# Attention entered without a barrier, and LayerNorm and context work moved between engines, in a four-block transformer kernel

## The edit

The barrier between the projections and attention goes. The queries of tile 0 are made among the last head's and last projections' work, in other PSUM banks; the keys' tables and the last scratch for the rotation move to other addresses. The gate weights are split in steps 2 and 3 of attention instead of ahead of it. In the first phase the statistics run three tiles ahead instead of two, and the context's low halves are made by VectorE. In the attention loop `outputs` comes ahead of `ranks` and one rotary copy earlier. In the memory stage ScalarE normalizes (x times the root plus a bias) instead of VectorE, and GpSimd makes the bias with one more small instruction. The diff, cut to its core:

```diff
+            dve.tensor_scalar(ln_nm[:, js, :], ln_mv[:, js, 0:1], -1.0, None, ALU.mult)
             dve.tensor_scalar(ln_ve[:, js, :], ln_mv[:, js, 1:2], EPS, None, ALU.add).then_inc(ln_var, 1)
 
-        def ln_normalize(dve, k, j, xn):
-            dve.wait_ge(ln_rstd, 2 * NT + k - LN_IT + 1)
+        def ln_normalize(act, k, j, xn):
+            act.wait_ge(ln_rstd, 2 * NT + 2 * (k - LN_IT) + 2)
             for s in range(LS):
                 if k > 0:
-                    dve.wait_ge(ln_turned, (k - 1) * LS + s + 1)
-                dve.tensor_scalar(xn[:, s, :], x[:, j * LS + s, :], ln_mv[:, j * LS + s, 0:1],
-                                  ln_rs[:, j * LS + s, :], ALU.subtract, ALU.mult).then_inc(ln_norm, 1)
+                    act.wait_ge(ln_turned, (k - 1) * LS + s + 1)
+                act.activation(xn[:, s, :], x[:, j * LS + s, :], ACT.Identity, bias=ln_nb[:, j * LS + s, :],
+                               scale=ln_rs[:, j * LS + s, :]).then_inc(ln_norm, 1)
...
+            pool.wait_ge(ln_rstd, 2 * NT + 2 * (k - LN_IT) + 1)
+            pool.tensor_tensor(ln_nb[:, js, :], ln_nm[:, js, :], ln_rs[:, js, :], ALU.mult).then_inc(ln_rstd, 1)
...
-            end_phase(sp, "sp")
+            sp.wait_ge(qkv_mm, len(KVQ))
+            sp.wait_ge(kr_sum, 2 * NB - 1)
...
-            project_pe("kr", NB - 1)
-            pe.wait_ge(prep_alo, H - 1)
-            project_pe("q", NB - 1, (0, 1))
-            end_phase(pe, "pe")
...
-            for a in range(2):
-                rope_pe(0, a)
-            for g in range(4):
-                heads_pe(0, g)
+            for h in range(H):
+                turn_tile(h)
+                if 4 <= h < H - 1:
+                    project_pe(*project_at(h))
+                if h == H - 1:
+                    pe.wait_ge(constant_set, 3)
+                    pe.wait_ge(qkv_l, low_at["kv", NB - 1] + 1)
+                    rope_pe(0, 0)
+                head_pe(h)
+                if h < 4:
+                    project_pe(*project_at(h))
+            pe.wait_ge(qkv_l, low_at["q", NB - 2] + 2)
+            rope_pe(0, 1)
+            project_pe("q", NB - 1, (0, 7))
+            heads_pe(0, 0)
+            heads_pe(0, 1)
+            pe.wait_ge(prep_alo, H)
+            project_pe("kr", NB - 1, (3, 4))
+            project_pe("kvt", NB - 1, turn=2)
+            heads_pe(0, 2)
+            heads_pe(0, 3)
+            pe.wait_ge(qkv_l, low_at["q", NB - 1] + 2)
             rope_turn(0, 0)
+            pe.wait_ge(seg_step, SEG_DONE)
+            pe.wait_ge(kr_sum, 2 * NB)
+            pe.wait_ge(kvt_cp, 2 * NB)
             for m in range(STEPS):
                 t, g = divmod(m, 4)
...
+                if m >= 4:
+                    outputs(m - 4)
                 if m in RANK_AT:
                     ranks(RANK_AT[m])
-                if m >= 4:
-                    outputs(m - 4)
...
             head_high(0)
             normalize_tile(0)
             for h in range(H):
                 if h + 1 < H:
+                    head_high(h + 1)
                     normalize_tile(h + 1)
-                    head_high(h + 1)
                 turned_high(h)
...
-            act.wait_ge(route_in, 16 * 7)
-            act.activation(gw_hi, gw32, ACT.Copy, scale=WS).then_inc(gate_s, 1)
-            for g in range(4):
-                heads_act(0, g)
             rope_act(0, 0)
             rope_act(0, 1)
+            project_act("q", NB - 1, (0, 7))
+            heads_act(0, 0)
+            heads_act(0, 1)
+            project_act("kr", NB - 1, (3, 4))
+            project_act("kvt", NB - 1, turn=2)
+            heads_act(0, 2)
+            heads_act(0, 3)
             rope_copy(0, 0)
             for m in range(STEPS):
                 t, g = divmod(m, 4)
@@ -1357,6 +1369,8 @@
                     rope_copy(t, 1)
                 if t + 1 < NT:
                     heads_act(t + 1, g)
+                    if g == 3:
+                        rope_copy(t + 1, 0)
...
-                    if g == 3:
-                        rope_copy(t + 1, 0)
                 split_act(m)
+                if m == 2:
+                    act.wait_ge(route_in, 16 * 7)
+                    act.activation(gw_hi, gw32, ACT.Copy, scale=WS).then_inc(gate_s, 1)
...
+            ln_normalize(act, LN_AT[2, 0], 0, xn[:, 0:LS, :])
             ln_high(act, LN_AT[2, 0], 0)
             act.wait_ge(consts_in, 96 + 16)
             act.activation(kw_hi, kw32, ACT.Copy, scale=WS).then_inc(pk_s, 1)
             for g in range(LN_IT):
                 if g + 1 < LN_IT:
+                    ln_normalize(act, LN_AT[2, g + 1], g + 1, xn[:, (g + 1) * LS:(g + 2) * LS, :])
                     ln_high(act, LN_AT[2, g + 1], g + 1)
                 memory_exps(g)
                 if g > 0:
+                    ln_normalize(act, LN_AT[3, g - 1], g - 1, xn[:, (g - 1) * LS:g * LS, :])
                     ln_high(act, LN_AT[3, g - 1], g - 1)
+            ln_normalize(act, LN_AT[3, 3], 3, xn[:, 3 * LS:4 * LS, :])
             mlp_split(0, 0)
             queries_high(0)
...
+            def context_low(j):
+                dve.wait_ge(ctx_h, j + 1)
+                dve.tensor_tensor(ctx_lo, ctx32, ctx_hi, ALU.subtract).then_inc(ctx_l, 1)
...
-            dve.wait_ge(gate_s, 1)
-            lo_of(gw_lo, gw32, WS, gw_hi).then_inc(gate_s, 1)
+            stats_of(0)
+            head_low(0)
+            stats_of(1)
+            stats_of(2)
+            for h in range(H):
+                kind, j = project_at(h - 1)
+                if kind == "kr":
+                    rotate_keys(j)
+                if h + 1 < H:
+                    head_low(h + 1)
+                if h + 3 < H:
+                    stats_of(h + 3)
+                turned_low(h)
+                if h >= 1:
+                    products_low(h - 1)
+                project_dve(kind, j)
+                if h == 0:
+                    dve.wait_ge(small_hi, 3)
+                    small_low(0, SW_A)
+                    context_low(0)
+                if h % 4 == 3 and h // 4 + 1 < NB:
+                    context_low(h // 4 + 1)
+                if h == 1:
+                    segment_scales()
+                if h == 4:
+                    dve.wait_ge(small_hi, 4)
+                    small_low(SW_A, SW)
+            rope_dve(0, 0)
+            products_low(H - 1)
+            rope_dve(0, 1)
+            project_dve("q", NB - 1, (0, 7))
+            heads_dve(0, 0)
+            heads_dve(0, 1)
+            rotate_keys(NB - 1, (3, 4))
+            heads_dve(0, 2)
+            project_dve("kr", NB - 1, (3, 4))
+            heads_dve(0, 3)
             dve.memset(gsc, 2.0)
...
+                if m == 3:
+                    dve.wait_ge(gate_s, 1)
+                    lo_of(gw_lo, gw32, WS, gw_hi).then_inc(gate_s, 1)
...
-            ln_normalize(dve, LN_AT[2, 0], 0, xn[:, 0:LS, :])
             quarter_stats(1)
             ln_low(dve, LN_AT[2, 0], 0)
             for j in range(2, AHEAD):
                 quarter_stats(j)
             for g in range(LN_IT):
-                if g + 1 < LN_IT:
-                    ln_normalize(dve, LN_AT[2, g + 1], g + 1, xn[:, (g + 1) * LS:(g + 2) * LS, :])
                 memory_max(g)
...
                 memory_low(g)
-                if g > 0:
-                    ln_normalize(dve, LN_AT[3, g - 1], g - 1, xn[:, (g - 1) * LS:g * LS, :])
                 memory_add(g)
                 if g + 2 == AHEAD:
...
             mlp_split(0, 0)
-            ln_normalize(dve, LN_AT[3, 3], 3, xn[:, 3 * LS:4 * LS, :])
             queries_low(0)
...
-            rstd_of(0)
-            rstd_of(1)
-            for h in range(H):
-                if h + 2 < H:
-                    rstd_of(h + 2)
-                if h == 0:
-                    context_low(0)
-                if 1 <= h <= 6:
-                    mask_part(h - 1)
-                if h % 4 == 3 and h // 4 + 1 < NB:
-                    context_low(h // 4 + 1)
-            end_phase(pool, "pool")
...
+            for h in range(3):
+                rstd_of(h)
+            for h in range(H):
+                if h + 3 < H:
+                    rstd_of(h + 3)
+                if 1 <= h <= 6:
+                    mask_part(h - 1)
```

More of the change, by code:

```diff
@@ L138, in build @@
         ln_rs = sb("ln_rs", [P, NT, 1])
+        ln_nm = sb("ln_nm", [P, NT, 1])
+        ln_nb = sb("ln_nb", [P, NT, 1])
         neg_half = sb("neg_half", [P, LS, 1])
@@ L231, in build @@
         sin_q = wr.take(R)
-        cos_k = wr.take(S)
-        sin_k = wr.take(S)
         att_end = wr.at
@@ L253, in build @@
         ln_xn_prep = pr.take(2, D)
+        ctx_at = pr.at
         ctx_hi = pr.take(DC, BLK, dt=F16)
@@ L256, in build @@
         ctx32 = pr.take(DC, BLK)
-        ln_nm = pr.take(NT, 1)
-        ln_nb = pr.take(NT, 1)
         segi = pr.take(B, dt=I32)
@@ L264, in build @@
         iota = pr.take(S)
+        cos_k = pr.take(S)
+        sin_k = pr.take(S)
         MB = B // 2
@@ L268, in build @@
         dist = mask_room.take(MB, S)
```

(65 more changed lines are left out.)

## The program it belongs to

```python
def _layernorm(x, axis=-1, eps=1e-05):
    m = jnp.mean(x, axis=axis, keepdims=True)
    v = jnp.var(x, axis=axis, keepdims=True)
    return (x - m) / jnp.sqrt(v + eps)
...
kv_c = kv @ W_kvc
q_c = q @ W_dq
...
k_rope = kv_c @ W_kr
q_rope = _rope(q_rope, lq)
k_rope = _rope(k_rope, lk)
...
out = jnp.einsum('bhqk,bkhd->bqhd', attn, v).reshape(b, lq, H * HD)
return out @ W_o
...
x = x + _L0_xattn_ref(_layernorm(x, axis=-1), ctx_2048, itok_BxS_0_1023, ...)
x = x + _L0_ffn_ref(_layernorm(x, axis=-1), ...)
x = x + _L1_xattn_ref(_layernorm(x, axis=-1), ctx_2048, mask_BxS2_bk0)
x = x + _L1_ffn_ref(_layernorm(x, axis=-1), ...)
```

## Where the time went without the edit

| | us |
|---|---|
| median of three runs (lowest to highest) | 2046.73 (2046.3 to 2047.96) |
| time of the profiled execution | 2048.18 |
| its span | 2046.3 |
| TensorE busy | 1828.1 (89%) |
| VectorE busy | 1181.8 (58%) |
| ScalarE busy | 882.7 (43%) |
| GpSimd busy | 853.7 (42%) |

### Profiler output for the unedited kernel

One profiled execution on the slowest core, in us unless ns is written; L12 is line 12 of the kernel. 1 busy time (PEld: TensorE's weight loads), 2 busy tenths in 40 slices (PEclk: granted clock), 3 DMA queues, 4 the chain that ended last, 5 costly groups with the idle time before them and its releaser, 6 DMA issues.

```text
span 2046.3 us, 39736 instructions
## 1 busy us (share of the span) xinstructions
PE 1828.1 (89%) x13029; PEld 1078.8 (53%) x13029; DVE 1181.8 (58%) x2660; ACT 882.7 (43%) x1807; POOL 853.7 (42%) x725
## 2 busy tenths in 40 slices
PE   4678998999897499999999999995689999999998
PEld 2346665666563266666666666663444434444443
DVE  6847786877764333433333333332866677777776
ACT  5638877787673144433344434432332121212121
POOL 5504445565556344334444444442001335445542
PEclk8989999999999699999999999997789999999999
DMA  6316577877844366666666665544000345555654
GB/s 248 126 34 191 179 171 184 174 175 185 169 108 101 138 144 162 148 154 144 139 144 149 168 154 111 95 88 122 32 32 1 123 159 196 176 205 185 208 182 155
DMA packets 149424, 294.82 MB, mean 144 GB/s; under 512 B 40464, under 2 KB 77968, under 8 KB 145104
## 3 DMA queue, kind: packets, MB, share of 16 engines
q1 hardware_dynamic: 98256, 157.48, 27.7%
q0 software_dynamic: 46368, 126.29, 25.2%
q10 hardware_dynamic: 4608, 8.52, 1.3%
HBM read 426.00 MB, written 78.33 MB: 246 GB/s over the span
## 4 chain that ended last, share of the span: by engine, by line
PE 67%; DMA 11%; DVE 9%; ACT 5%; issue 5%; POOL 2%; SPq 1%; another core or an unknown queue 0%; ACTq 0%; POOLq 0%; DVEq 0%
PE bank L201 18%; PE bank L203 18%; PE bank L202 18%; DMA x_sum<-x,work_arena 6%; DVE work_arena L1518 3%; PE bank L1022 2%; DMA work_arena<-in_moe_w 2%; PE bank L1049 1%; ACT xt_arena L1298 1%; DMA x<-token_rows,work_arena 1%; PE bank L910 1%; DVE ln_st L155 1%; DMA work_arena<-in_head_w 1%; PE bank L903 1%; PE bank L869 1%
## 5 line engine op out<-in xcount | busy, mean ns | idle before, releaser
L201 PE MATMUL bank<-work_arena,xt_arena 128*128 (+1 forms) x1285 | 417.0, 327 | 3.2 <-DVE xt_arena L2028 2.4
L202 PE MATMUL bank<-work_arena,xt_arena 128*128 (+1 forms) x1285 | 417.0, 326 | 0.0
L203 PE MATMUL bank<-work_arena,xt_arena 128*128 (+1 forms) x1285 | 416.9, 326 | 0.0
L2291 POOL DMA_INDIRECT x_sum<-x,work_arena x111 | 178.1, 1604 | 401.2 <-DMA x_sum<-x,work_arena 175.2
L201 PE MATMUL bank<-work_arena 128*128 128x512 f16 (+1 forms) x680 | 258.4, 383 | 34.6 <-DVE work_arena L2062 10.1
L2016 DVE TENSOR_TENSOR xt_arena<-xt_arena,bank 128x352 f32<-128x352 f32 x111 | 57.9, 521 | 373.0 <-PE bank L203 346.4
L202 PE MATMUL bank<-work_arena 128*128 128x512 f16 (+1 forms) x680 | 259.4, 384 | 0.0
L203 PE MATMUL bank<-work_arena 128*128 128x512 f16 (+1 forms) x680 | 258.6, 383 | 0.0
L201 PE MATMUL bank<-xt_arena,work_arena 128*128 128x512 f16 x560 | 213.4, 381 | 3.7 <-DVE work_arena L1584 2.7
L203 PE MATMUL bank<-xt_arena,work_arena 128*128 128x512 f16 x560 | 213.1, 381 | 0.0
L202 PE MATMUL bank<-xt_arena,work_arena 128*128 128x512 f16 x560 | 213.1, 381 | 0.0
(11 more groups left out here) (268 smaller groups left out, 3850.9 us busy)
## 6 DMA issues: line engine op xcount, KB each, us to landing
work_arena<-expert_w SPq DMA_DIRECT2D x111, 1408.0 KB
work_arena<-expert_w SPq DMA_DIRECT2D x111, 768.0 KB
work_arena<-in_moe_w SPq DMA_DIRECT2D x64, 352.0 KB
expert_w<-work_arena SPq DMA_DIRECT2D x86, 176.0 KB
work_arena<-in_moe_w SPq DMA_DIRECT2D x48, 256.0 KB
work_arena<-in_mlp_w SPq DMA_DIRECT2D x8, 1536.0 KB
work_arena<-in_head_w SPq DMA_DIRECT2D x16, 512.0 KB, 4.4
expert_w<-work_arena SPq DMA_DIRECT2D x64, 128.0 KB
```

The costliest lines, as they stand in the source:

```text
L201: pe.matmul(o, a_hi, b_hi, start=start, stop=False)
L202: pe.matmul(o, a_hi, b_lo, start=False, stop=False)
L203: return pe.matmul(o, a_lo, b_hi, start=False, stop=stop)
L2291: pool.indirect_dma_start(out=xacc[:, :], out_offset=bass.IndirectOffsetOnAxis(ap=rid[:, i:i + 1], axis=0), in_=ysb[:, b % YB, :], in_offs ...
```

## Forecast, written ahead of the run

The prediction named no single bound: 1,400 us of expert and MLP work only shifts, and gains of 13 us (seam), 6 (preparation) and 4 (memory stage) sum to 23, so 2046.7 - 23 gives about 2024 us, range 2011 to 2036.

## Timing with the edit

| | before | after |
|---|---|---|
| median, us (10 runs each) | 2045.88 (2038.43 to 2050.02) | 2018.06 (2014.69 to 2035.59) |
| span of the profiled execution, us | 2046.3 | 2015.2 |
| VectorE, ScalarE, GpSimd busy, us | 1181.8, 882.7, 853.7 | 1168.4, 899.7, 824.2 |

The account below looks back on a forecast made before the run.

Parts of the forecast that it names:

- The seam: Between projections and attention: 7.5 us of barrier and loads off the path, half of the 11.7 us prologue overlapped; 13 us gained.
- the rotary copies between the heads: Attention loop: in-order waits, named only within the losing case, where new waits hold each of 64 steps by 0.3 us.
- The preparation: Before attention: context halves cost VectorE about 2.2 us, VectorE comes out even, context ready some 2 us sooner; about 6 us gained.
- The memory stage: Normalizing leaves VectorE, busy 78.7 of 98 us, for ScalarE, which gets 26 us more; net 4 us gained.
- GpSimd's reply: Memory stage: VectorE, busy with normalizing among other work, waits there for this reply; no separate size given.
- the order of the last group: Memory stage, last group: ScalarE's order of normalizing, three weight pieces and conversions gives back about 2 us.
- only shifts: Expert and MLP work, 1,400 us: none of the three places that matter lies in it.
- The losing case: ScalarE bounds the memory stage and in-order waits slow attention: 19 us lost against 14 gained, 2052 us; slower given 0.03.

## Looking back

### Why the prediction was right, and which of its terms were not

The prediction gave 2024 us in a range of 2011 to 2036. 2018.06 us was measured, and the gain by the ratio is 24.6 us against 23 us forecast. The direction held by its main term, the entry into attention without a barrier. That the size came out so close is partly luck: a term that was left out came in for two that showed no gain.

The main cause of the measured outcome is two edits. The seam between projections and attention lost its barrier (10.4 us lost when it is put back), and in the attention loop one copy on ScalarE moved ahead of the exponentials (11 us lost when it is put back alone, 7.2 us gained when it alone is moved). Together that is 18 to 21 us of the 24.6 us. Each of these figures has an interval of 6 or 7 us to each side, and the remainder is not assigned.

- The seam was forecast at 13 us, from taking away the barrier, the loads behind it and half of the prologue that ran alone. This was right, and the first scores show it: they came 13.3 us sooner (144.5 to 131.2 us). With barrier, loads and old prologue put back into the changed kernel it lost 10.4 us (ratio 0.9931 against 0.988) and its first scores stood at 143.4 us. Four profiles with the new seam and the new preparation have 131.2 to 133.6 us, 132.6 us on average; against these the delay is 10.8 us, close to the 10.4 us lost. The last scores of the kernel with the old seam came 18.2 us later, though in the slowest of its executions: nothing shows the loop giving the delay back.
- The attention loop had no term: the prediction named the rotary copies between the heads only as a possible loss. This is the step that failed, a line of the diff that was named and not priced from the trace. In the kernel before, TensorE's scores waited 18.0 us, in 13 places, for ScalarE's copy of the turned rotary queries, which stood behind the step's exponentials. With the copy put back there alone the changed kernel lost 11 us (0.9934 against 0.988); the kernel before with nothing but the copy moved up gained 7.2 us (0.9965). TensorE's idle time in the loop agrees, 9.9 us more in the one and 10.5 us less in the other. It is less than the 18.0 us because a part of the wait moved to the transposes of the rotary queries, 9.0 us before and 14.9 us after. The method of the Trainium skill ("Perfetto Trace Analysis", section Optimization Strategy: find the gaps of the limiting engine and the semaphore that blocks it) leads to this wait, and the trace agrees: between 163 and 628 us TensorE's idle time adds up to 44.1 us over its groups, 16.9 us of it this wait.
- The preparation, "about 6 us": no gain shows. The prices were nearly right: a context half takes 2.29 us on VectorE against the forecast 2.2 us (twice the 1.21 us it was worked out from would be 2.4), and the weights' low half next to it 1.22 us instead of 3.55. Wrong was the step from there to a gain. VectorE's busy time came out even (66.1 against 65.0 us of the same 76), and ScalarE's waits for GpSimd, which did go away (16.0 us with the old order), came back mostly as waits for TensorE's products (17.5 against 6.7 us at the largest group). VectorE waited for the weights' high halves as before, 11.6 against 11.4 us. With the whole old preparation the changed kernel had its first scores at 130.4 us, not the 137 us that the term asks for, and the same time (ratio 0.9876). A rival stays untested: TensorE's granted clock in that stretch was 0.78 after against 0.87 with the old preparation, its products took 3.7 us longer, and this may have covered a gain.
- An instruction of VectorE that reads two tensors from SBUF took 3.55 us while GpSimd worked, beside 1.21 us alone. It ended 1.1 us after GpSimd's own instruction (95.27 and 94.19 us), so it seems to have stood until that one was done. The Trainium skill states a contention of this kind ("GPSIMD Engine Reference", section 1, Specifications: its SBUF interfaces are shared with VectorE, with contention where VectorE has two SBUF inputs). This case's trace agrees: a low half whose value comes from PSUM took 0.68 us while another context half ran on GpSimd.
- The memory stage, "net 4 us": no gain, and probably a small loss. VectorE's relief (82.0 to 68.2 us of 102.6) bought nothing, since VectorE's share was not what set the stage's length. TensorE waited 24.6 us for normalized tiles before, 24.6 us after, and 25.2 us with normalizing put back on VectorE. Nor was GpSimd's reply, which the prediction had VectorE wait for, a large wait: it ended 2.1 us of VectorE's idle time in the stage before. Normalizing four tiles took 2.93 us on ScalarE against 1.92 us on VectorE. With normalizing put back on VectorE the stretch was shorter, over all profiles by 1.6 us on average (128.2 against 129.8 us, with ranges that overlap); that kernel's own ratio, 0.9855 against 0.988, fits but does not decide. That the order of the last group costs about 2 us was foreseen: that group took 2.6 us longer, 2.2 us of it from one weight piece on ScalarE and one more low half on VectorE.
- That the expert and MLP work "only shifts" is nearly true. The stretch from the last scores to the memory stage was 5.5 us shorter, which lies within its spread of 788.1 to 798.0 us over the eight profiles. The MLP's additions took 490.7 against 489.4 us. Four of the eight kernels have 489.3 or 489.4 us and four 490.7 or 490.8 us; three of the first four normalize on VectorE and one on ScalarE, so this 1.3 us is not explained.
- The losing case ended at 2052 us by setting 19 us of waits in the loop against 14 us gained at the seam and before it. The terms for these two places add up to 19 us, with which it would have ended at about 2047 us. Nothing of it came: the loop got 15.6 us shorter in the profiles.

What stays open is whether the ranks' new place behind the outputs is worth anything. With it undone the kernel had a ratio of 0.992 (0.9891 to 0.9948) against 0.988 (0.9855 to 0.9906), and 12.5 us of waiting for VectorE's masks came back, but 8.0 us left the wait of the rotary transposes and the profiled loop grew by 0.9 us only.

### What to carry to other kernels

For every line that a change moves, ask the trace who waited for it before the move, however small it looks: a 1.0 us copy moved up by 3.8 us in ScalarE's order was worth 7 to 11 us over 16 tiles. Do not count the whole wait: the copy's was 16.9 us, but in the kernel after the wait at another of TensorE's products was 5.9 us longer. Taking work from the busiest engine pays only where that engine sets the length of the waits; in the memory stage TensorE's wait stayed at 24.6 us whichever engine normalized. A barrier costs what it makes stand alone on both sides, and here the barrier with the loads issued behind it was 7.5 of the 19.2 us between VectorE's last low half of the projections and the transposes ahead of the first scores.

### What the runs showed that was not expected

The attention loop's length varies more from profile to profile than several of the edits are worth. Identical loop code took 468.9 us in the changed kernel's profile and 455.1 us in that of the kernel with normalizing back on VectorE, with ScalarE waiting 50.3 against 40.8 us for expert weight pieces to land (ScalarE's groups over the loop, in the same order). Whether this comes with the execution or with the kernel is not shown, since each has one profile:

```profile
L1334 ACT ACTIVATE work_arena<-work_arena 128x704 f16<-128x704 f32 (+1 forms) x72 | 50.8, 720 | 32.4 <-DMA work_arena<-in_moe_w 32.0 <-issue 0.4
...
L1334 ACT ACTIVATE xt_arena<-work_arena 128x704 f16<-128x704 f32 (+1 forms) x35 | 25.3, 723 | 18.3 <-DMA work_arena<-in_moe_w 18.3
```

```profile
L1331 ACT ACTIVATE work_arena<-work_arena 128x704 f16<-128x704 f32 (+1 forms) x71 | 50.3, 722 | 27.7 <-DMA work_arena<-in_moe_w 26.7 <-issue 1.0
...
L1331 ACT ACTIVATE xt_arena<-work_arena 128x704 f16<-128x704 f32 (+1 forms) x35 | 25.3, 723 | 14.1 <-DMA work_arena<-in_moe_w 14.1
```

The loops still sort by the copy, if narrowly: 480.1 and 484.5 us with it late, 455.1 to 477.9 us in the six profiles with it early.
